# Reordered loads, and projection biases brought in as 128 copies, in an attention and expert-mixture block on eight cores

## The chip, the cores and the metric

The kernel runs on all 8 NeuronCores of one Trainium2 chip. Each core works on one image of the batch and no core speaks to another. The metric is the device time of one execution in microseconds (us), that of the slowest core; lower is better.

## The reference, cut to what matters

One block of a network on an array `x` of shape (8, 256, 32, 32), that is 1024 tokens of 256 channels for each core:

```python
def ref(x):
    u = ln_c(x)                                  # normalise over the 256 channels
    Q = elu(wq @ u + bq) + 1                     # 8 heads of 32
    K = elu(wk @ u + bk) + 1
    V = (wv @ u + bv) / L
    KV = einsum('bhld,bhlv->bhdv', K, V)
    Z = 1 / (einsum('bhld,bhd->bhl', Q, K.sum(-2)) + 1e-6)
    x = x + wo @ (einsum('bhld,bhdv,bhl->bhlv', Q, KV, Z) * L) + bo
    t = tokens(x); n = ln_t(t)                   # 1024 tokens of 256
    g = softmax(n @ W_gate + b_gate) - 0.25 * sigmoid(n @ W_thr + b_thr)
    w = where(g >= 0, g, 0); w = w / sum(w)
    return t + sum_e w[e] * (n @ W_exp[e] + b_exp[e])    # 8 experts of 256 x 256
```

The change concerns `bk` and `bq`, the biases of the key and query projections, and the order in which inputs arrive.

## The kernel before, in words

A core's 1024 tokens are 8 tiles of 128 tokens, taken in 4 pairs (`p` = 0 to 3). The input comes twice: channels first (`x_in`, "image p" of a pair, 256 KB, `load_image(p)`), which TensorE multiplies, and tokens first (`x_tok`, "tokens p" of a pair, 256 KB, `load_tokens(p)`), from which VectorE (DVE) takes mean and variance and which is normalised for the values. All arithmetic is in 32 bits.

**Loads.** Every input but one is loaded from SyncE's queue (SP), one DMA after another without a wait: wk, image 0, tokens 0, image 1, image 2, image 3, tokens 1, wq, tokens 2, the wide biases `b_og` (bo, b_gate, b_thr in 128 copies, 132.5 KB), tokens 3, expert biases, wv, its last row, expert columns group 0 and 1, wo, expert columns group 2 and 3. One 2 KB row with bk and bq goes over ScalarE's queue into the last row of `b_pad`, whose other 127 rows GpSimd (POOL) sets to zero.

**Order by hand.** Each engine has its own list of calls, in which it works strictly in order; engines wait for each other by semaphores. What matters here is the start:

- TensorE (PE): `warm_up`, `project_first_keys(0)`, `weight_means(0)`, `project_first_keys(1)`, `spread_biases`, `project_keys(1)`, `(2)`, `(3)`, `weight_means(1)`, `add_keys(0)`, `project_queries(0)`, `(1)`, `add_keys(1)` to `(3)`, `sum_keys`. `spread_biases` (L952) multiplies a square of ones with `b_pad`, so that all 128 partitions get both bias rows.
- DVE: `weight_pairs(0)`, `weights_in(0)` (L642, makes `k_w`), `input_stats(0)` (L658, L661; waits for tokens 0), `centre_keys` (L673), `keys_out(0)` (L684, multiplies by the deviation's inverse and adds the key bias), `input_stats(1)` (waits for tokens 1), `weight_pairs(1)`, `keys_map(0)` (L689), `input_stats(2)`, `weights_in(1)` (L642, makes `q_w`, waits for TensorE's `weight_means(1)`), `keys_out(1)`, `input_stats(3)`, `keys_map(1)`, ...
- ScalarE (ACT): `key_centres` (L487), `projection_biases` (L455, copies the spread biases plus 1 out of PSUM), `normalise(0)` (L492), `keys_exp(0)` (L499), `normalise(1)`, `output_bias` (L471), `keys_exp(1)`, `normalise(2)`, `keys_exp(2)`, `(3)`, `queries_exp(0)`, four `experts_high` (L481), `queries_exp(1)`, `experts_high(4)` (waits for expert columns group 2), ..., `products_out` (L513, writes `xk`).
- POOL: for each pair `scale_input(p)` (L317, L319, L322: the deviation's inverse and the shift, which ScalarE's `normalise(p)` waits for), between them `add_bias(0)` (L341); later the low parts of the expert columns (L347) and `dot_queries(1)` (L354).

`keys_exp(p)` reads what `keys_out(p)` wrote, and `keys_map(p)` reads what `keys_exp(p)` wrote.

Of the kernel before, what the change touches and what calls it, by code (L numbers as in the profile page):

```python
# [8 lines left out]
ACT = mybir.ActivationFunctionType  # L9
# [3 lines left out]
P = 128  # L13
C, SIDE = 256, 32
# [5 lines left out]
E = 8  # L20
# [14 lines left out]
FLAT = 2  # L35
B_COLS = 2 * C
B_ROW = P - 1
GATE_OPS = 8
# [27 lines left out]

def build(nc, x_cm, x_tm, wk, wq, wv, wv_last, wo, b_rows, b_wide, w_gated, b_exp, out):
    ctx = ExitStack()
    with ctx:
        def sb(name, shape, dt=F32):  # L70
            return ctx.enter_context(nc.sbuf_tensor(name, shape, dt))
# [4 lines left out]
        def sem(name):  # L76
            return ctx.enter_context(nc.semaphore(name))
# [4 lines left out]
        ident = sb("ident", [P, P])  # L82
        ones = sb("ones", [P, P])
        varied = sb("varied", [P, P], mybir.dt.int32)
# [12 lines left out]
        last_row = sb("last_row", [P, P])  # L97
        b_pad = sb("b_pad", [B_ROW + 1, B_COLS])
        b_kq1 = sb("b_kq1", [P, 2 * C])
        b_og = sb("b_og", [P, C + E + 1])  # L100
        b_o, b_g = b_og[:, 0:C], b_og[:, C:C + E + 1]
        bo_copy = sb("bo_copy", [P, C])
# [76 lines left out]
        p_tn, p_g = banks[6], banks[7]  # L179
        p_bkq = banks[6]  # L180
        p_ksum = banks[4][:, 0:C]
# [15 lines left out]
        ld_w = [sem("ld_wk"), sem("ld_wq")]  # L197
        ld_wv, ld_wo, ld_b, ld_be = (sem(n) for n in ("ld_wv", "ld_wo", "ld_b", "ld_be"))
        ld_og = sem("ld_og")
        ld_wv_last, wv_set = sem("ld_wv_last"), sem("wv_set")  # L200
# [3 lines left out]
        y_stored = sem("y_stored")  # L204
        const_set, ones_set, pad_set = sem("const_set"), sem("ones_set"), sem("pad_set")
# [3 lines left out]
        bias_spread, bias_set = sem("bias_spread"), sem("bias_set")  # L209
        be_hi_set, be_set, we_hi_set = sem("be_hi_set"), sem("be_set"), sem("we_hi_set")  # L210
# [36 lines left out]
        def _(sp):  # L247
            def load_image(p):
                sp.dma_start(x_in[:, p].rearrange("p k l -> p (k l)"), x_cm[p]).then_inc(cm_loaded[p], 16)
# [40 lines left out]
        def _(gp):  # L290
            gp.iota(varied[:, :], [[30011, P]], base=0x3F800000, channel_multiplier=34567).then_inc(varied_set, 1)
            gp.memset(b_pad[0:B_ROW, :], 0.0).then_inc(pad_set, 1)
            gp.memset(ident[:, :], 0.0).then_inc(const_set, 1)
# [43 lines left out]
            def add_bias(p):  # L337
                if p == 0:
                    gp.wait_ge(ld_og, 16)
# [109 lines left out]
        def _(act):  # L449
            act.dma_start(b_pad[B_ROW:B_ROW + 1, :], b_rows).then_inc(ld_b, 16)  # L450
            act.activation(first_exp[:, :], nc.const_aps.tensor(1.0, [P, 1], F32), ACT.Exp)

            def projection_biases():
                act.wait_ge(bias_spread, 1)
                act.activation(b_kq1[:, :], p_bkq[:, :], ACT.Identity, bias=1.0).then_inc(bias_set, 1)  # L455

# [12 lines left out]
            def output_bias():  # L469
                act.wait_ge(ld_og, 16)  # L470
                act.activation(bo_copy[:, :], b_o, ACT.Copy, scale=1.0 / C, accum_out=bo_mean[:, :]).then_inc(bo_mean_set, 1)  # L471
# [162 lines left out]
        def _(dve):  # L634
# [41 lines left out]
            def keys_out(p):  # L676
                if p == 0:
                    dve.wait_ge(bias_set, 1)
                    dve.wait_ge(k_centred, 2)
                dve.wait_ge(k_projected, 2 * p + 2)  # L680
                dve.wait_ge(rstd1_set, p + 1)
                for i in range(2):
                    t, at = 2 * p + i, slice(i * C, (i + 1) * C)
                    dve.scalar_tensor_tensor(k_banks[p][:, at], k_banks[p][:, at], rstd1[:, t:t + 1], b_kq1[:, 0:C],  # L684
                                             ALU.mult, ALU.add).then_inc(k_t_set, 1)
# [5 lines left out]

            def queries_in(p):
                dve.wait_ge(q_projected, 2 * p + 2)
                for i in range(2):
                    t, at = 2 * p + i, slice(i * C, (i + 1) * C)
                    dve.scalar_tensor_tensor(q_banks[p][:, at], q_banks[p][:, at], rstd1[:, t:t + 1],  # L696
                                             b_kq1[:, C:2 * C], ALU.mult, ALU.add).then_inc(q_t_set, 1)

# [70 lines left out]
            def gate_logits(t):  # L769
                i = t % 2  # L770
                if t == 0:
                    dve.wait_ge(ld_og, 16)
# [155 lines left out]
        def _(pe):  # L928
# [11 lines left out]
            def warm_up(n):  # L940
# [228 lines left out]
            project_first_keys(1)  # L1169
            spread_biases()  # L1170
            project_keys(1)
# [83 lines left out]
```

## Time and profile before

| | us |
|---|---|
| three runs, median (lowest to highest) | 92.89 (92.7 to 92.92) |
| the profiled execution, its own time | 93.76 |
| its span on the slowest core, core 1 | 91.9 |
| spans of the eight cores | 89.9 to 91.9 |
| TensorE busy on core 1 | 86.8 (94%) |
| DVE, ACT, POOL busy on core 1 | 69.8, 44.2, 62.0 |

A span runs from a core's first instruction to its last. The profiled execution takes 1.86 us more than its longest span, and 0.87 us more than the median of the runs. PEld is TensorE's load of the stationary operand, which overlaps its matmuls. "Idle before" in a row is the time that the engine stood still just before it, and the arrow names what ended it. A row with x2 or x24 merges that many instructions of one form; its duration reaches from the first one's start to the last one's end.

### The profile page before, as it was taken

What the parts mean: (1) busy time and instruction counts of PE and PEld (TensorE: products, weight loads), DVE (VectorE), ACT (ScalarE), POOL (GpSimd) and SP (SyncE); (2) the same over time, 40 slices, a digit from 0 to 9 for tenths busy, and PEclk for the clock granted to TensorE, in tenths of its full rate; (3) what the DMA queues carried; (4) which work ended last, traced back from release to release, by engine and by line L of the source; (5) the groups of instructions that cost most, each with busy time, mean ns of one, the idle gap of its engine ahead of it and who ended that gap; (6) DMA issues with size and microseconds to landing.
All of it is one profiled execution on the core that took longest, in us unless ns stands there. A gap on an engine that the chain in (4) does not pass through costs nothing.

```text
span 91.9 us, 1713 instructions; the slowest of 8 cores (89.9 to 91.9 us)
## 1 busy us (share of the span) xinstructions
PE 86.8 (94%) x472; PEld 75.0 (82%) x472; DVE 69.8 (76%) x229; ACT 44.2 (48%) x131; POOL 62.0 (67%) x125
## 2 busy tenths in 40 slices
PE   6996999999999999999999999999999999999940
PEld 6983888888788888898888898898899899888840
DVE  1116788999859699899797997895885975989860
ACT  4100746779976767541545355246266156353100
POOL 6600638999999999530689998689838549458600
PEclk9999999999999999999999999999999999999997
DMA  1769999896000000000000101002001001001021
GB/s 31 218 149 307 292 305 312 252 325 254 10 7 0 0 0 0 0 4 0 7 0 0 57 0 56 4 0 64 0 0 57 0 0 57 0 0 57 7 61 57
DMA packets 4379, 6.78 MB, mean 74 GB/s; under 512 B 433, under 2 KB 1809, under 8 KB 4370
## 3 DMA queue, kind: packets, MB, share of 16 engines
q1 hardware_dynamic: 4368, 6.67, 23.4%
q8 instruction: 4, 0.07, 0.3%
q14 instruction: 5, 0.04, 0.2%
q10 hardware_dynamic: 2, 0.00, 0.0%
HBM read 5.62 MB, written 1.05 MB: 73 GB/s over the span
## 4 chain that ended last, share of the span: by engine, by line
PE 72%; DVE 8%; DMA 7%; ACT 5%; issue 2%; SPq 1%; DVEq 0%
PE bank L931 63%; DMA x_in<-in_x_cm 7%; ACT we_hi L481 3%; DVE bank L684 2%; DVE acc_last L865 2%; PE bank L1030 2%; PE bank L1057 2%; ACT q_e L503 1%; PE bank L1124 1%; PE bank L1006 1%; PE bank L1015 1%; ACT wo_c L461 1%; DVE bank L696 1%; PE bank L1112 1%; PE bank L999 1%
## 5 line engine op out<-in xcount | busy, mean ns | idle before, releaser
L931 PE MATMUL bank<-we_hi,n_hi 128*128 128x512 f32 (+2 forms) x82 | 22.8, 359 | 0.0
L931 PE MATMUL bank<-we_hi,n_lo 128*128 128x512 f32 (+2 forms) x82 | 21.8, 347 | 0.0
L931 PE MATMUL bank<-we_lo,n_hi 128*128 128x512 f32 (+2 forms) x82 | 21.6, 345 | 0.0
L931 PEld LDWEIGHTS bank<-we_lo,n_hi 128*128 128x128 f32 x82 | 14.2, 188 | 2.1
L931 PEld LDWEIGHTS bank<-we_hi,n_lo 128*128 128x128 f32 x82 | 14.1, 188 | 2.1
L813 DVE SCALAR_TENSOR_TENSOR acc<-bank,w_scale,acc 128x256 f32<-128x256 f32 x28 | 13.5, 481 | 0.8 <-PE bank L931 0.4
L931 PEld LDWEIGHTS bank<-we_hi,n_hi 128*128 128x128 f32 x82 | 13.2, 189 | 1.0
L534 ACT ACTIVATE square<-x 128x256 f32<-128x256 f32 x8 | 3.4, 419 | 12.0 <-DVE x L750 12.0
L347 POOL TENSOR_TENSOR we_lo<-we_raw,we_hi 128x512 fp32r<-128x512 f32 (+1 forms) x6 | 8.9, 1510 | 0.1
L397 POOL TENSOR_TENSOR triple<-bias_sum,x_in 128x256 f32<-128x256 f32 x7 | 5.2, 737 | 5.3 <-ACT x_in L572 5.2
L539 ACT ACTIVATE n_hi<-bank 128x256 fp32r<-128x256 f32 x8 | 3.1, 386 | 9.7 <-PE bank L1057 9.7
L931 PE MATMUL bank<-q_w,x_in 128*128 128x256 f32 x32 | 7.7, 379 | 0.0
L993 PE MATMUL bank<-k_o,n 128*128 128x256 f32 x32 | 7.2, 379 | 0.0
L993 PEld LDWEIGHTS bank<-k_o,n 128*128 128x128 f32 x32 | 6.1, 190 | 0.8
L931 PEld LDWEIGHTS bank<-q_w,x_in 128*128 128x128 f32 x32 | 5.9, 190 | 0.7
L931 PEld LDWEIGHTS bank<-k_w,x_in 128*128 128x128 f32 x24 | 4.5, 190 | 2.1 <-issue 1.5
L931 PE MATMUL bank<-k_w,x_in 128*128 128x256 f32 x24 | 5.4, 382 | 0.7 <-DMA x_in<-in_x_cm 0.7
L385 POOL TENSOR_TENSOR pair_sum<-x_in 128x256 f32<-128x256 f32 x7 | 5.1, 735 | 1.2 <-ACT x_in L555 1.2
L402 POOL TENSOR_TENSOR y<-acc,triple 128x256 f32<-128x256 f32 x7 | 5.2, 736 | 1.0
L317 POOL TENSOR_SCALAR var<-stats 128x2 f32<-128x2 f32 x4 | 0.8, 211 | 7.2 <-DVE stats L661 7.0
L391 POOL TENSOR_TENSOR bias_sum<-pair_sum,x_in 128x256 f32<-128x256 f32 x7 | 5.2, 738 | 0.0
L341 POOL TENSOR_TENSOR x_res<-x_tok,b_og 128x512 f32<-128x512 f32 x4 | 5.1, 1285 | 0.0
(138 smaller groups left out, 193.2 us busy)
## 6 DMA issues: line engine op xcount, KB each, us to landing
we_raw<-in_w_gated SPq DMA_DIRECT2D x3, 512.0 KB, 11.4
x_in<-in_x_cm SPq DMA_DIRECT2D x4, 256.0 KB, 6.9
x_tok<-in_x_tm SPq DMA_DIRECT2D x4, 256.0 KB, 8.3
out_x<-y SPq DMA_DIRECT2D x8, 128.0 KB, 2.0
we_raw<-in_w_gated SPq DMA_DIRECT2D x1, 522.0 KB, 9.9
wkq_t<-in_wk SPq DMA_DIRECT2D x1, 256.0 KB, 2.7
wkq_t<-in_wq SPq DMA_DIRECT2D x1, 256.0 KB, 8.3
wv_t<-in_wv SPq DMA_DIRECT2D x1, 256.0 KB, 8.5
```

What stands on the lines that cost most here:

```text
L341: gp.tensor_tensor(x_res[:, pair(p)], x_tok[:, pair(p)], b_o.unsqueeze(1).to_broadcast([P, 2, C]), ALU.add).then_inc(x_res_set, 1)
L347: gp.tensor_tensor(we_lo[:, k, cols], we_raw[:, k, cols], f32(we_hi[:, k, cols]), ALU.subtract).then_inc(we_lo_gp, 1)
L385: gp.tensor_tensor(pair_sum[:, :], scaled[:, t % 2, 0], scaled[:, t % 2, 1], ALU.add).then_inc(pair_set, 1)
L391: gp.tensor_tensor(bias_sum[:, :], pair_sum[:, :], scaled7[:, t % 2], ALU.add).then_inc(bias_sum_set, 1)
L397: gp.tensor_tensor(triple[:, :], bias_sum[:, :], b_term[:, t % 2], ALU.add).then_inc(triple_set, 1)
L402: gp.tensor_tensor(y[:, t], acc[:, t % 2], triple[:, :], ALU.add).then_inc(y_set, 1)
L481: act.activation(we_hi[:, k, padded(GROUPS[g])], we_raw[:, k, padded(GROUPS[g])], ACT.Copy).then_inc(we_hi_set, 1)
L534: act.activation(square[:, :], x2[:, i], ACT.Square, accum_out=power[:, i:i + 1]).then_inc(power_set, 1)
L539: act.activation(flat(n2_hi[:, t % 2]), p_tn[:, 0:C], ACT.Copy).then_inc(n2_hi_set, 1)
L813: dve.scalar_tensor_tensor(acc[:, i], psum, w_scale[:, i, e:e + 1], acc[:, i] if base is None else base, ALU.mult, ALU.add).then_inc(acc_s ...
L931: m = pe.matmul(to, a, b, start=first and n == 0, stop=last and n == len(terms) - 1)
L993: last = pe.matmul(xk_banks[c][:, 0:C], n1[:, t, half(c)], k_o[:, t], start=t == 0, stop=t == TILES - 1)
```

## The change

1. `load_image(1)` is issued ahead of `load_tokens(0)`.
2. bk is loaded in 128 copies (128 KB) behind image 2, on SyncE's queue. bq joins the wide biases, which grow from 132.5 to 260.5 KB.
3. `spread_biases` on TensorE goes, and with it `ones` (a memset on DVE), `b_pad` (a memset on POOL) and the 2 KB load on ScalarE's queue.
4. ScalarE's one `projection_biases` (128 x 512 out of PSUM) becomes `key_bias` (128 x 256 out of SBUF) in its place, and `query_bias` (128 x 256) behind `output_bias`, so just ahead of `keys_exp(1)`. `queries_in(0)` on DVE now waits for the latter.

```diff
             load_projection(0, wk)
             load_image(0)
+            load_image(1)
             load_tokens(0)
-            load_image(1)
             load_image(2)
+            sp.dma_start(b_key_in[:, :], b_key).then_inc(ld_b_key, 16)
             load_image(3)
             load_tokens(1)
             load_projection(1, wq)
             load_tokens(2)
-            sp.dma_start(b_og[:, :], b_wide).then_inc(ld_og, 16)
+            sp.dma_start(b_wide_in[:, :], b_wide).then_inc(ld_wide, 16)
             load_tokens(3)
...
-            gp.memset(b_pad[0:B_ROW, :], 0.0).then_inc(pad_set, 1)
...
-            act.dma_start(b_pad[B_ROW:B_ROW + 1, :], b_rows).then_inc(ld_b, 16)
...
-            def projection_biases():
-                act.wait_ge(bias_spread, 1)
-                act.activation(b_kq1[:, :], p_bkq[:, :], ACT.Identity, bias=1.0).then_inc(bias_set, 1)
+            def key_bias():
+                act.wait_ge(ld_b_key, 16)
+                act.activation(b_k1[:, :], b_key_in[:, :], ACT.Identity, bias=1.0).then_inc(b_k_set, 1)
+
+            def query_bias():
+                act.wait_ge(ld_wide, 16)
+                act.activation(b_q1[:, :], b_q, ACT.Identity, bias=1.0).then_inc(b_q_set, 1)
...
             key_centres()
-            projection_biases()
+            key_bias()
             normalise(0)
             keys_exp(0)
             normalise(1)
             output_bias()
+            query_bias()
             keys_exp(1)
...
                 if p == 0:
-                    dve.wait_ge(bias_set, 1)
+                    dve.wait_ge(b_k_set, 1)
                     dve.wait_ge(k_centred, 2)
...
             def queries_in(p):
+                if p == 0:
+                    dve.wait_ge(b_q_set, 1)
                 dve.wait_ge(q_projected, 2 * p + 2)
...
             dve.memset(cen_n[:, :], -1.0 / C).then_inc(ones_set, 1)
-            dve.memset(ones[:, :], 1.0).then_inc(ones_set, 1)
...
-            def spread_biases():
-                pe.wait_ge(ones_set, 2)
-                pe.wait_ge(pad_set, 1)
-                pe.wait_ge(ld_b, 16)
-                pe.matmul(p_bkq[:, :], ones[0:B_ROW + 1, :], b_pad[:, :], start=True, stop=True).then_inc(bias_spread, 1)
...
             project_first_keys(1)
-            spread_biases()
             project_keys(1)
```

## Rows read from the trace of the kernel before

**Rows 1.** The cores' spans and granted clock, three of eight.

```profile
core 0: 91.7 us, clock 1.000
core 1: 91.9 us, clock 0.994
...
core 4: 91.3 us, clock 1.000
```

**Rows 2.** Core 1 by stretches: length, busy of PE, PEld, DVE, ACT, POOL, clock, DMA, GB/s.

```profile
9.00:14.20 5.20, 5.20 (x24) 4.61 (x25) 4.14 (x13) 3.00 (x6) 2.58 (x7) 1.00 1.00 299
14.20:25.40 11.20, 10.99 (x51) 9.32 (x50) 10.49 (x27) 9.53 (x22) 10.52 (x18) 1.00 0.69 225
```

**Rows 3.** The chain that ended last, core 1: start, duration, what.

```profile
2.23 6.62 DMA x_in<-in_x_cm
...
8.98 5.42 PE bank L931 x24
```

**Rows 4.** Core 1 in order of time, up to the query weights: start, duration, instruction.

```profile
7.26 1.02 PE L952 MATMUL bank<-b_pad,ones 128*128 128x512 f32 x2
...
8.12 0.75 DVE L658 BATCH_NORM_STATS2 sums<-x_tok 128x6 f32<-128x256 f32 x2 [0.77 <-DMA x_tok<-in_x_tm]
...
11.80 0.75 DVE L658 BATCH_NORM_STATS2 sums<-x_tok 128x6 f32<-128x256 f32 x2 [0.40 <-DMA x_tok<-in_x_tm]
...
14.55 1.09 ACT L492 ACTIVATE n<-x_tok,shift,rstd 128x255 f32<-128x255 f32 x2 [1.99 <-POOL shift L322]
...
14.87 0.76 DVE L642 TENSOR_TENSOR q_w<-bank,wkq_t 128x256 f32<-128x256 f32 x2 [0.32 <-PE bank L959]
```

**Rows 5.** Core 1 in order of time, from the output bias to the key products.

```profile
15.55 0.40 ACT L471 ACTIVATE bo_copy<-b_og 128x256 f32<-128x256 f32 x1
...
15.86 0.19 ACT L471 ACTIVATION_READ_ACCUMULATOR bo_copy<-b_og 128x1 f32 x1
...
16.45 0.69 ACT L499 ACTIVATE k_e<-bank,neg_one 128x512 f32<-128x512 f32 x1 [0.40 <-DVE bank L684]
...
17.20 0.66 DVE L689 SCALAR_TENSOR_TENSOR k_o<-k_e,bank 128x512 f32<-128x512 f32 x1
...
24.98 0.65 ACT L513 ACTIVATE xk<-bank 128x256 f32<-128x256 f32 x2
```

**Rows 6.** Core 0 in order of time.

```profile
8.23 0.74 DVE L658 BATCH_NORM_STATS2 sums<-x_tok 128x6 f32<-128x256 f32 x2
9.08 5.34 PE L931 MATMUL bank<-k_w,x_in 128*128 128x256 f32 x24
11.41 0.74 DVE L658 BATCH_NORM_STATS2 sums<-x_tok 128x6 f32<-128x256 f32 x2
...
16.47 0.69 ACT L499 ACTIVATE k_e<-bank,neg_one 128x512 f32<-128x512 f32 x1 [0.83 <-DVE bank L684]
...
24.98 0.66 ACT L513 ACTIVATE xk<-bank 128x256 f32<-128x256 f32 x2
```

**Rows 7.** Core 4: expert columns group 2, its issue and its time to landing.

```profile
L257 SPq DMA_DIRECT2D we_raw<-in_w_gated x1: 566/566/566, 10.7 to 10.7; - x1
...
DMA to landing us min/median/max: 11.8/11.8/11.8
```

**Rows 8.** Core 4 in order of time: the first reader of that group.

```profile
23.11 0.62 ACT L481 ACTIVATE we_hi<-we_raw 128x512 fp32r<-128x512 f32 x1
```

**Rows 9.** Core 0 in order of time, from the second dot of queries to the first gate product.

```profile
27.41 1.27 POOL L354 TENSOR_TENSOR q_dot<-q_o,k_sum 128x512 f32<-128x512 f32 x1
...
33.50 0.56 PE L931 MATMUL bank<-we_hi,n_hi 128*128 128x266 f32 x2
```

**Rows 10.** The same of core 1, with the scaled queries on DVE between.

```profile
27.59 1.26 POOL L354 TENSOR_TENSOR q_dot<-q_o,k_sum 128x512 f32<-128x512 f32 x1
...
28.59 0.82 DVE L733 TENSOR_TENSOR qz<-q_o,z 128x512 f32<-128x512 f32 x1
...
33.59 0.56 PE L931 MATMUL bank<-we_hi,n_hi 128*128 128x266 f32 x2
```

More of the change, by code:

```diff
@@ L35 @@
 FLAT = 2
-B_COLS = 2 * C
-B_ROW = P - 1
 GATE_OPS = 8
@@ L64, in padded, with build @@
     return slice(AHEAD + at.start, AHEAD + at.stop)
-def build(nc, x_cm, x_tm, wk, wq, wv, wv_last, wo, b_rows, b_wide, w_gated, b_exp, out):
+def build(nc, x_cm, x_tm, wk, wq, wv, wv_last, wo, b_key, b_wide, w_gated, b_exp, out):
     ctx = ExitStack()
@@ L82, in build @@
         ident = sb("ident", [P, P])
-        ones = sb("ones", [P, P])
         varied = sb("varied", [P, P], mybir.dt.int32)
@@ L97, in build @@
         last_row = sb("last_row", [P, P])
[L98 to L101, printed above, removed]
+        b_key_in = sb("b_key_in", [P, C])
+        b_wide_in = sb("b_wide_in", [P, 2 * C + E + 1])
+        b_k1, b_q1 = sb("b_k1", [P, C]), sb("b_q1", [P, C])
+        b_q, b_o, b_g = b_wide_in[:, 0:C], b_wide_in[:, C:2 * C], b_wide_in[:, 2 * C:2 * C + E + 1]
         bo_copy = sb("bo_copy", [P, C])
@@ L179, in build @@
         p_tn, p_g = banks[6], banks[7]
-        p_bkq = banks[6]
         p_ksum = banks[4][:, 0:C]
@@ L197, in build @@
         ld_w = [sem("ld_wk"), sem("ld_wq")]
-        ld_wv, ld_wo, ld_b, ld_be = (sem(n) for n in ("ld_wv", "ld_wo", "ld_b", "ld_be"))
-        ld_og = sem("ld_og")
+        ld_wv, ld_wo, ld_b_key, ld_be = (sem(n) for n in ("ld_wv", "ld_wo", "ld_b_key", "ld_be"))
+        ld_wide = sem("ld_wide")
         ld_wv_last, wv_set = sem("ld_wv_last"), sem("wv_set")
@@ L204, in build @@
         y_stored = sem("y_stored")
-        const_set, ones_set, pad_set = sem("const_set"), sem("ones_set"), sem("pad_set")
+        const_set, ones_set = sem("const_set"), sem("ones_set")
         varied_set, n1_gp = sem("varied_set"), sem("n1_gp")
@@ L208, in build @@
         wo_mean, wo_set, bo_mean_set = sem("wo_mean"), sem("wo_set"), sem("bo_mean_set")
-        bias_spread, bias_set = sem("bias_spread"), sem("bias_set")
+        b_k_set, b_q_set = sem("b_k_set"), sem("b_q_set")
         be_hi_set, be_set, we_hi_set = sem("be_hi_set"), sem("be_set"), sem("we_hi_set")
@@ L338, in add_bias @@
                 if p == 0:
-                    gp.wait_ge(ld_og, 16)
+                    gp.wait_ge(ld_wide, 16)
                 gp.wait_ge(tm_loaded[p], 16)
@@ L469, in output_bias @@
             def output_bias():
-                act.wait_ge(ld_og, 16)
+                act.wait_ge(ld_wide, 16)
                 act.activation(bo_copy[:, :], b_o, ACT.Copy, scale=1.0 / C, accum_out=bo_mean[:, :]).then_inc(bo_mean_set, 1)
@@ L683, in keys_out @@
                     t, at = 2 * p + i, slice(i * C, (i + 1) * C)
-                    dve.scalar_tensor_tensor(k_banks[p][:, at], k_banks[p][:, at], rstd1[:, t:t + 1], b_kq1[:, 0:C],
+                    dve.scalar_tensor_tensor(k_banks[p][:, at], k_banks[p][:, at], rstd1[:, t:t + 1], b_k1[:, :],
                                              ALU.mult, ALU.add).then_inc(k_t_set, 1)
@@ L696, in queries_in @@
                     dve.scalar_tensor_tensor(q_banks[p][:, at], q_banks[p][:, at], rstd1[:, t:t + 1],
-                                             b_kq1[:, C:2 * C], ALU.mult, ALU.add).then_inc(q_t_set, 1)
+                                             b_q1[:, :], ALU.mult, ALU.add).then_inc(q_t_set, 1)
             def queries_map(p):
@@ L771, in gate_logits @@
                 if t == 0:
-                    dve.wait_ge(ld_og, 16)
+                    dve.wait_ge(ld_wide, 16)
                 dve.wait_ge(gated, t + 1)
@@ L1215 @@
     x_cm, x_tm = _np.ascontiguousarray(x_cm), _np.ascontiguousarray(x_tm)
-    rows = _np.concatenate([given("L0_conv_bk"), given("L0_conv_bq")])
-    wide = _np.concatenate([given(name) for name in ("L0_conv_bo", "L0_ffn_b_gate", "L0_ffn_b_thr")])
+    wide = _np.concatenate([given(name) for name in ("L0_conv_bq", "L0_conv_bo", "L0_ffn_b_gate", "L0_ffn_b_thr")])
     w_exp = given("L0_ffn_W_exp")
@@ L1238 @@
         "wo": fold(given("L0_conv_wo").T),
-        "b_rows": _np.ascontiguousarray(rows.reshape(1, -1)),
+        "b_key": _np.ascontiguousarray(_np.broadcast_to(given("L0_conv_bk"), (P, C))),
         "b_wide": _np.ascontiguousarray(_np.broadcast_to(wide, (P, wide.shape[0]))),
```

## The prediction, made before the changed kernel ran

> **What bounds the kernel now.** I read the spans of the cores first [rows 1], then the stretches of the slowest core [rows 2], then its chain [rows 3], and last single engines at the start. The slowest core's chain runs from 2.23 us through the landing of image 1 at 2.23 + 6.62 = 8.85 us to TensorE, which starts `project_keys` at 8.98 [rows 3]. From there TensorE has no gap: it is busy for 5.20 of 5.20 us and for 10.99 of the next 11.20 [rows 2]. So at first sight image 1, and with it whatever lets TensorE start earlier, sets the time.
>
> The second look is at who else is nearly as late. In the stretch from 14.20 to 25.40 DVE is busy for 10.49 us, POOL for 10.52 and ScalarE for 9.53 of 11.20 [rows 2]: the four engines run in lockstep, and the one that is late paces the rest. I use one mark for that pace, the start of `keys_exp(1)` on ScalarE, at 16.45 on core 1 and 16.47 on core 0. From it to the copy of the key products it takes 24.98 − 16.45 = 8.53 us and 24.98 − 16.47 = 8.51 us on the two cores [rows 5, 6], so the rest follows the mark. Two paths lead to it:
>
> - *TensorE's*: `project_keys` starts, 24 products, the means, `q_w` on DVE, `keys_out(1)`, the mark. On core 1 16.45 − 8.98 = 7.47 us, on core 0 16.47 − 9.08 = 7.39 [rows 3, 5, 6]. This one decides now: DVE stood idle for 0.32 us for `q_w`, and ScalarE for 0.40 us ahead of the mark [rows 4, 5].
> - *The tokens'*: tokens 0 land, DVE takes their statistics and writes `keys_out(0)`, then the statistics of tokens 1, POOL's shift, `normalise(1)`, `output_bias`, the mark. On core 0, where nothing waits between, the statistics of tokens 1 start 11.41 − 8.23 = 3.18 us after those of tokens 0 [rows 6]. `normalise(1)` starts 14.55 − 11.80 = 2.75 us after those, and ScalarE is done with `output_bias` at 15.86 + 0.19 = 16.05 [rows 4, 5].
>
> **The change, part by part.** *The reorder.* As many bytes stand ahead of the fourth load as before, so I put tokens 0 where image 1 landed (8.85 on core 1) and image 1 where tokens 0 landed (DVE waited for them until 8.12 [rows 4]). TensorE's path gains 0.73 us by it, the tokens' path loses 0.73.
>
> *The bias matmuls.* They take 1.02 us [rows 4] and go. On core 1 they end at 8.28, before image 1 lands, and cost nothing; on core 0 the projections start at 9.08 right behind them, without a wait [rows 6], and could start up to 0.86 earlier (two starts of 0.43 us). What hides them otherwise is the wait for image 1. The memsets of `ones` and `b_pad` and the 2 KB load lie at the very start, ahead of any wait for inputs; I take them at nothing. If their cover were gone they would cost the start, not the mark.
>
> *TensorE's new path.* On core 1 it starts at about 8.22 and would give the mark at 8.22 + 7.47 = 15.69, 0.76 us earlier than now.
>
> *The key biases' load.* 128 KB more ahead of image 3 and tokens 1. On core 1 three loads of 256 KB (images 2 and 3, tokens 1) take from 8.85 to 11.80, so 0.98 us each and 0.49 us for 128 KB [rows 3, 4]; the bounds are 0 (the queue has air) and 0.98 (as a whole load). I take 0.49: tokens 1 at 12.29. The Trainium skill's page "DMA: Bandwidth & Descriptors", Specifications, has a limit of about 358 GB/s for a core's share of HBM. By that, my estimate for 128 KB is 0.37 us, and the sum below would be 0.12 us smaller on core 1.
>
> *Key bias on ScalarE.* 128 x 256 where there was 128 x 512, at the same place; `normalise(0)` behind it waits for POOL anyway. Its load should land about half a load behind image 2, near 10.3, and DVE wants the result at about 11.3. No gain and no loss; a loss if it lands over half a us later than that.
>
> *Query bias on ScalarE.* It has no row; the nearest of its size, `bo_copy`, takes 0.40 us and lets the next instruction start 0.31 later [rows 5]. Between 0.31 and 0.50 us (the copy itself with a slower start), I take 0.31. It stands directly ahead of the mark. Today the 0.40 us of idle time hides it; once the tokens' path decides, that idle time is gone and it counts in full. Behind it wait `keys_exp(1)`, `normalise(2)` and `keys_exp(2)` on ScalarE, and `keys_map(1)` on DVE, which starts at 17.20 right as the exponentials end at 17.14 [rows 5]. Its own load, now 260.5 KB, lands before `output_bias` wants it.
>
> *The tokens' new path.* From the statistics of tokens 1: 2.75 to `normalise(1)`, 16.05 − 14.55 − 0.09 of overlap = 1.41 to the end of `output_bias`, 0.31 for the query bias, 4.47 us in all. The statistics of tokens 1 start at the later of (tokens 0 + 0.03 + 3.18) and (tokens 1 + 0.01).
>
> - Core 1: the later of 8.88 + 3.18 = 12.06 and 12.30. The mark comes at 12.30 + 4.47 = 16.77, which is 0.32 us later than now.
> - A core that waits for the fourth load alone: that load + 3.21 + 4.47 = + 7.68, against 16.45 − 8.85 = 7.60 now: 0.08 us later.
> - Core 0, whose tokens 0 were not waited for: 11.41 + 4.47 = 15.88 against 16.47, which is 0.59 us earlier.
>
> *A cost behind the mark.* POOL follows DVE's statistics too, and will stand 0.2 to 0.3 us later against the mark than on core 0 now. Core 1 shows what that does: its `dot_queries(1)` starts 0.18 us later, the DVE product beside it takes 0.82 us, and the first gate product comes 33.59 − 24.98 = 8.61 us after the key products are copied, against 8.52 on core 0 [rows 5, 6, 9, 10]. So 0.09 us for all cores that don't pay it yet, 0 to 0.1 for core 1. The Trainium skill's page "SBUF — State Buffer", Who interferes with whom, has a DVE instruction with two SBUF inputs blocked until a GpSimd instruction that reads SBUF ends. By that the product would be held for the whole overlap and I would add 0.3 us instead of 0.09.
>
> *The later loads.* 256 KB more stand ahead of the expert columns, 0.98 us by the rate above. Group 2 lands on core 4 at 10.7 + 11.8 = 22.5, and is read at 23.11 [rows 7, 8]: 0.6 us of cover, so ScalarE would stand for 0.4. Core 4 has a span 0.6 us shorter than core 1's [rows 1], so this alone doesn't move the end.
>
> **The sum.** Core 1: + 0.32; the cores that wait for the fourth load: 0.08 + 0.09 = + 0.17; core 0: − 0.59 + 0.09 = − 0.50, perhaps − 0.4 where POOL holds back `keys_out(3)`. The slowest of eight is the one whose loads are late, so between + 0.17 and + 0.32. I take + 0.2. The profiled span would be 92.1 and the median 92.89 + 0.2 = 93.1.
>
> **The rivals.**
> *The gain comes through* (faster): the slowest core is one like core 0, where TensorE waits for the bias matmuls and not for image 1. For it: core 0 is only 0.2 us behind core 1 [rows 1]. Against it: in this profile the slowest core waits for image 1. It decides if the statistics of tokens 1 start before 11.9 us, since 11.9 + 4.47 + 0.09 is core 1's mark of now. Time: 92.89 − 0.4 = 92.5.
> *The later loads decide* (slower): expert columns group 2 lands behind ScalarE's want of it on a slow core too. On core 4 the cover is gone at 0.6 us of delay, and it passes core 1 at 0.6 more; if 256 KB cost twice 0.98, ScalarE stands for 1.96 − 0.6 = 1.36 us there, its span is 91.3 + 1.36 = 92.7, and the time is 92.89 + 0.8 = 93.7.
> *The key biases' load is late*: `keys_out(0)` on DVE waits for it, and everything of the tokens' path with it; landing 0.5 us too late gives 93.3 to 93.5.
> *No net change*: the slowest core is one with + 0.08 and without POOL's cost; 92.95.
>
> **How the numbers follow.** My forecast with its neighbour of no net change has 0.62 (92.9 to 93.25), the gain 0.20, later loads 0.10, late key biases 0.08. A measurement here tells 0.3% (0.28 us) from no change, so "same" is 92.61 to 93.17. Faster: 0.18 of the gain's 0.20. Same: 0.02, and 0.45 of the forecast's 0.62. Slower: its other 0.17, and both slower rivals, 0.35. The range reaches from the gain, 92.5, to the late biases, 93.5; alone, the forecast has 92.9 to 93.25.
>
> **What the changed profile would show.** Right: TensorE's `project_keys` starts 0.7 to 1.0 us earlier and then stops for DVE, ahead of `weight_means(1)` or `add_keys(0)`; DVE has no idle time ahead of `q_w`, but waits longer for tokens 0; the query bias stands directly ahead of `keys_exp(1)` and ScalarE has no idle time between them; the mark lies at 16.5 to 16.8 on the slowest core. Wrong: a mark before 16.3 there; a wait of ScalarE for expert columns; tokens 1 later than 12.6; tokens 0 landing earlier than the fourth place would have it.

## The result, and the profile after

The changed kernel takes 93.62 us (median of 8 runs, 93.22 to 93.9), the kernel before 93.0 us in the runs beside them. The ratio is 1.0076, with a 95% interval of [1.005, 1.0103]: slower by 0.7 us, where 93.1 us and a range to 93.5 had been forecast. Two later comparisons of the same kernels on other chips gave 1.0047 [1.0029, 1.0064] and 1.0053 [1.0025, 1.008], so that the loss is 0.4 to 0.7 us. Every ratio compares executions in the faster of two states that the program has; the profiles of *reorder_only* and *residual_behind* are of executions in the slower one, so single cores are read there and not the time.

The profiled execution took 93.40 us. Its cores come first; core 4 has the longest span and answers to core 1 in [rows 1].

```profile
core 3: 90.4 us, clock 1.000
core 4: 91.5 us, clock 1.000
```

These 91.5 us are not to be set against the 91.9 of [rows 1]. The profiled execution of before was 0.8 us over its timed ones, and the time from the first gate product to the end was up to 58.3 us on its cores, because the last store landed up to 2.44 us after its issue; here it is 57.6 to 57.7, with 1.72 to 1.83 us for that store. From the first gate product to the start of the last `y` both kernels take 54.95 to 54.99 us on every core. So everything that the change does lies ahead of the first gate product, and is compared up to there.

The chain that ended last, core 4, as shares of the span by line (the page's fourth part):

```profile
PE bank L932 57%; DMA x_tok<-in_x_tm 7%; ACT we_hi L480 3%; POOL rstd L315 2%; DVE acc_last L867 2%; PE bank L1025 2%; PE bank L1052 2%; DVE sums L658 2%; ACT q_e L502 1%; POOL x_res L337 1%; POOL shift L318 1%; PE bank L1119 1%; PE bank L1001 1%; PE bank L1010 1%; SPq L245 1%
```

Image 1, where the chain of [rows 3] began, is gone from it; tokens 0 have its place, and POOL has come in with `rstd`, `x_res` and `shift`. By stretches of core 4 (columns as in [rows 2]):

```profile
9.00:14.20 5.20, 5.10 (x24) 3.88 (x22) 4.52 (x15) 2.81 (x6) 2.40 (x6) 1.00 1.01 325
14.20:25.40 11.20, 10.86 (x48) 8.90 (x48) 10.86 (x28) 9.43 (x22) 10.32 (x18) 1.00 0.69 224
```

Against core 1 of before, DVE is busy for 10.86 instead of 10.49 of 11.20 us in the second stretch, and TensorE for 0.13 us less. Core 4 in order of time, up to the mark (columns as in [rows 4]):

```profile
7.97 5.45 PE L932 MATMUL bank<-k_w,x_in 128*128 128x256 f32 x24
...
8.89 0.75 DVE L658 BATCH_NORM_STATS2 sums<-x_tok 128x6 f32<-128x256 f32 x2 [0.97 <-DMA x_tok<-in_x_tm]
...
10.55 0.41 ACT L450 ACTIVATE b_k<-b_key_in 128x256 f32<-128x256 f32 x1
...
12.07 0.74 DVE L658 BATCH_NORM_STATS2 sums<-x_tok 128x6 f32<-128x256 f32 x2
...
14.85 0.72 DVE L642 TENSOR_TENSOR q_w<-bank,wkq_t 128x256 f32<-128x256 f32 x2
...
16.21 0.40 ACT L454 ACTIVATE b_q<-b_wide_in 128x256 f32<-128x256 f32 x1
...
16.52 0.66 ACT L498 ACTIVATE k_e<-bank,neg_one 128x512 f32<-128x512 f32 x1
```

TensorE starts 0.9 us before tokens 0 are there; DVE waits 0.97 us for them and then has no idle time over 0.1 us, not ahead of `q_w` either; the query bias stands right ahead of the mark. Tokens 0, the fourth load, land at 8.87, so the mark comes 7.65 us behind them, where 7.68 was worked out. Behind the mark the same core shows what was not worked out:

```profile
16.54 1.28 POOL L337 TENSOR_TENSOR x_res<-x_tok,b_wide_in 128x512 f32<-128x512 f32 x1
...
18.19 0.70 POOL L315 TENSOR_TENSOR rstd<-var,neg_half 128x2 f32<-128x2 f32 x1
...
18.99 0.88 DVE L684 SCALAR_TENSOR_TENSOR bank<-bank,rstd,b_k 128x256 f32<-128x256 f32 x2 [0.16 <-POOL rstd L315]
...
25.26 0.64 ACT L512 ACTIVATE xk<-bank 128x256 f32<-128x256 f32 x2
...
27.93 1.27 POOL L350 TENSOR_TENSOR q_dot<-q_o,k_sum 128x512 f32<-128x512 f32 x1
...
28.87 0.88 DVE L735 TENSOR_TENSOR qz<-q_o,z 128x512 f32<-128x512 f32 x1
...
33.93 0.56 PE L932 MATMUL bank<-we_hi,n_hi 128*128 128x266 f32 x2
```

Before the change, core 1 and then core 0 had:

```profile
16.17 1.27 POOL L341 TENSOR_TENSOR x_res<-x_tok,b_og 128x512 f32<-128x512 f32 x1
...
15.87 1.27 POOL L341 TENSOR_TENSOR x_res<-x_tok,b_og 128x512 f32<-128x512 f32 x1
```

POOL's `add_bias(0)` (`x_res`) starts with the mark; before, it started 0.28 us ahead of it on core 1 and 0.60 us ahead on core 0. `scale_input(3)` is queued behind it, so its `rstd` ends at 18.89 and `keys_out(3)` waits. The key products are copied 25.26 − 16.52 = 8.74 us behind the mark. Later `qz` takes 0.88 us beside POOL's `q_dot`, and the first gate product comes 33.93 − 25.26 = 8.67 us behind the copy. For the cores that wait for their fourth load alone:

| | before | changed | forecast change | measured change |
|---|---|---|---|---|
| fourth load to mark | 7.60 | 7.65 | + 0.08 | + 0.05 |
| mark to copy of key products | 8.51 | 8.74 | } + 0.09 | + 0.23 |
| copy to first gate product | 8.52 | 8.67 | } | + 0.15 |
| sum | 24.63 | 25.06 | + 0.17 | + 0.43 |

Five of the eight cores of this profile are such cores (mark 7.65 to 7.67 us behind the fourth load). In the two later profiles of the changed kernel there are one and two; on the others tokens 1 come later than the fourth load allows for, and the mark stands 7.7 to 8.7 us behind it.

### The profile page after: what moved, and what is told of

Read it like the earlier page. It is cut to its first block, busy times and chain, and to the rows that moved or that the text cites. A ratio compares the mean times of both kernels' runs of the same rounds, so it can differ in the third digit from the quotient of the medians.

```text
span 91.5 us, 1708 instructions; the slowest of 8 cores (90.4 to 91.5 us)
## 1 busy us (share of the span) xinstructions
PE 87.3 (95%) x470; PEld 74.6 (82%) x470; DVE 69.9 (76%) x228; ACT 44.1 (48%) x132; POOL 61.4 (67%) x124
## 4 chain that ended last, share of the span: by engine, by line
PE 66%; DVE 7%; DMA 7%; ACT 7%; POOL 5%; issue 2%; SPq 1%; DVEq 0%; POOLq 0%
PE bank L932 57%; DMA x_tok<-in_x_tm 7%; ACT we_hi L480 3%; POOL rstd L315 2%; DVE acc_last L867 2%; PE bank L1025 2%; PE bank L1052 2%; DVE sums L658 2%; ACT q_e L502 1%; POOL x_res L337 1%; POOL shift L318 1%; PE bank L1119 1%; PE bank L1001 1%; PE bank L1010 1%; SPq L245 1%
## 5 line engine op out<-in xcount | busy, mean ns | idle before, releaser
L337 POOL TENSOR_TENSOR x_res<-x_tok,b_wide_in 128x512 f32<-128x512 f32 x4 | 5.2, 1288 | 0.0
## 6 DMA issues: line engine op xcount, KB each, us to landing
b_wide_in<-in_b_wide SPq DMA_DIRECT2D x1, 260.5 KB, 8.1
```

## The experiments

Theory (of POOL): the two terms behind the mark, 0.23 and 0.15 us, make the loss; both come from POOL's lateness against the mark, which comes with the reorder. Rivals are the extra bytes ahead of tokens 1 (load theory) and the query bias copy ahead of the mark. "Mark", "copy" and "gate" below mean the points of the table. Line numbers shift where an edit adds lines.

**One part alone.** Three kernels of one comparison. *reorder_only* is the kernel before with the two loads exchanged:

```
             load_image(0)
-            load_tokens(0)
             load_image(1)
+            load_tokens(0)
```

> The kernel before with one edit: image 1 is issued ahead of tokens 0; the bias matmuls, the 2 KB load and the one bias copy stay. Mark: the start of the second pair's key exponential; in the changed kernel it comes 7.65 us after the fourth load, keys_out(3) on DVE waits for POOL's deviation, the key products are copied 8.74 us after the mark and the first gate product starts 8.66 us after that (7.60, 8.51 and 8.52 before). POOL theory: what slows is that POOL's residual add (1.28 us) stands ahead of the fourth pair's statistics and the whole token path now starts from the fourth load. Then this kernel has the same loss without any of the bias edits: 8.7 to 8.75 and 8.6 to 8.7 us in the two stretches, 93.3 to 93.5 us, ratio 1.003 to 1.006. Rival, the query bias ahead of the mark (0.31 us on ScalarE) is the loss: this kernel doesn't have it and stays at 93.0. Rival, the 256 KB more: also 93.0.

Measured: 1.0059 [1.0009, 1.011]. Core 3 in order of time:

```profile
16.57 0.69 ACT L499 ACTIVATE k_e<-bank,neg_one 128x512 f32<-128x512 f32 x1
16.73 1.27 POOL L341 TENSOR_TENSOR x_res<-x_tok,b_og 128x512 f32<-128x512 f32 x1
...
19.17 0.89 DVE L684 SCALAR_TENSOR_TENSOR bank<-bank,rstd,b_kq 128x256 f32<-128x256 f32 x2 [0.26 <-POOL rstd L319]
...
25.44 0.65 ACT L513 ACTIVATE xk<-bank 128x256 f32<-128x256 f32 x2
```

POOL is later still (0.16 behind the mark), the wait is 0.26, the copy comes 8.87 behind the mark, the gate 8.67 behind the copy. The mark itself comes at 7.54, since no query bias stands ahead of it: 7.54 + 8.87 + 8.67 = 25.08, where the full change has 25.06. Seven of the eight cores agree within 0.03 us. So the reorder alone makes the whole of the table's loss, in the trace; its ratio has too wide an interval to say as much.

*biases_only* is the changed kernel with the two loads back in the order of before.

> The changed kernel with tokens 0 issued ahead of image 1 again; the 128 copies, the missing bias matmuls and the query bias stay. POOL theory: tokens 0 come third, so POOL has its deviations early again; DVE waits for nothing at keys_out(3), the stretch from mark to key products is 8.51 to 8.6 and the time is that of before or a little less on cores where TensorE waited for the bias matmuls: 92.8 to 93.1. Query bias as the loss: it stands ahead of the mark here too, but costs only where the token path decides; this rival says 93.3 or more. 256 KB more as the loss: 93.4 to 93.6, all of it stays.

Measured: 1.0035 [1.0014, 1.0056]; the POOL theory had expected no loss. Tokens 1 land at 11.45 on the mean of the cores, against 10.63 in *reorder_only* on the same chip, and on most cores the mark now follows them by 4.5 to 4.7 us, 7.9 to 8.4 behind the fourth load. The copy comes 8.64 to 9.26 behind the mark. DVE waits for POOL's `rstd` on three cores (0.15 to 0.25 us), and ScalarE for expert columns on cores 1 and 2 (0.26 and 0.24 us). The key bias is late too, on five cores, by up to 0.64 us. Core 1:

```profile
9.86 0.88 DVE L684 SCALAR_TENSOR_TENSOR bank<-bank,rstd,b_k 128x256 f32<-128x256 f32 x2 [0.64 <-ACT b_k L450]
```

DVE then still waits for tokens 1, so this one is covered. So a late POOL doesn't need the reorder; here it comes with late tokens 1. The bias part has a price of its own, part of which hides behind the reorder's in the full change, and the intervals of the two parts overlap: the times alone do not say which costs more.

*query_bias_later* is the changed kernel with the copy behind `normalise(2)`:

```
             output_bias()
-            query_bias()
             keys_exp(1)
             normalise(2)
+            query_bias()
```

> The changed kernel, with query_bias moved behind keys_exp(1) and normalise(2), where ScalarE stands idle for 0.7 us. Query bias as the loss: the mark comes 0.25 to 0.3 us earlier and the time falls by as much, to 93.3. POOL theory: the mark comes 0.1 us earlier only (7.55 us after the fourth load, DVE's path decides), and since keys_out(3) waits for POOL anyway the key products are copied at the same time as before the edit; the time stays at 93.5 to 93.65.

Measured: 1.0058 [1.0028, 1.0087]. The mark comes 0.12 us earlier (7.53), the wait for POOL's `rstd` grows to 0.27 and the copy comes 8.87 behind the mark: the key products are there at the same time. The query bias is not the loss.

**More bytes.** *key_bias_twice* is the changed kernel with a second load of 128 KB, which nobody reads, behind the first; *after_again* is the changed kernel beside it.

```
             sp.dma_start(b_key_in[:, :], b_key).then_inc(ld_b_key, 16)
+            sp.dma_start(b_key_spare[:, :], b_key).then_inc(ld_b_spare, 16)
```

> The changed kernel, with the 128 KB of key biases loaded a second time (into a spare tile) right behind the first. Load theory: tokens 1 land 0.4 to 0.65 us later; since the statistics of tokens 1 can start 3.2 us after the fourth load and tokens 1 now land 2.9 us after it on the mean, some 0.3 us come on top of the changed kernel: ratio to before 1.009 to 1.012, and the mark follows tokens 1 by 4.5 us on most cores. POOL theory alone, with loads at no cost: as the changed kernel.

> The changed kernel once more, to be compared with the next three on the same chip. All theories: 93.6 to 93.9, ratio to before 1.005 to 1.01. Mark 7.65 us after the fourth load, key products 8.74 us behind it, first gate product 8.66 us behind those.

Measured: 1.0089 [1.0067, 1.0111] against 1.0047 [1.0029, 1.0064]. Core 7 of *key_bias_twice*:

```profile
12.39 0.75 DVE L662 BATCH_NORM_STATS2 sums<-x_tok 128x6 f32<-128x256 f32 x2 [1.45 <-DMA x_tok<-in_x_tm]
...
16.85 0.67 ACT L502 ACTIVATE k_e<-bank,neg_one 128x512 f32<-128x512 f32 x1
```

DVE stands 1.45 us for tokens 1, and the mark comes 4.46 behind their statistics, as the prediction's 4.47. Tokens 1 land at 11.94 on the mean of the cores instead of 11.11: 0.83 us for 128 KB, as in the pair above (0.82), where 0.49 was taken. These are single executions. Three profiles of the changed kernel alone have 11.00, 11.11 and 11.54, and before has 10.92; on the chip of the pair above, the four kernels with the key biases' load have 11.15 to 11.45 and the one without 10.63, so 0.5 to 0.8 us. In the changed kernel most of it is covered, as the tokens' path has 3.2 us from tokens 0 to these statistics anyway. The Trainium skill's page "DMA: Bandwidth & Descriptors", Specifications, has about 358 GB/s for a core's share, by which I had estimated 0.37 us; both pairs measured more than twice that, and the measurement decides.

**POOL's order mended.** In *half_residual* `add_bias(0)` is cut in two, one tile on each side of `scale_input(3)`; in *residual_behind* all of it stands behind.

```
             scale_input(2)
-            add_bias(0)
+            add_bias_tile(0)
             scale_input(3)
+            add_bias_tile(1)
```

> The changed kernel, with POOL's residual add of pair 0 cut into two tiles, one ahead of scale_input(3) and one behind it. POOL theory: the deviation of pair 3 is ready before DVE wants it, the stretch from the mark to the key products falls from 8.74 to 8.5 to 8.6 us, and the time by 0.15 to 0.25 us against the changed kernel's 93.6, so 93.35 to 93.45, ratio to before about 1.004. Query bias or bytes as the loss: nothing moves, 93.6.

> The changed kernel, with POOL's whole add_bias(0) moved behind scale_input(3). POOL theory: the deviation of pair 3 is ready when DVE wants it, keys_out(3) doesn't wait, and the stretch from the mark to the key products falls from 8.74 to 8.51 us. POOL itself ends up 0.2 to 0.7 us later, so the first gate product may come later than 8.66. Net 0 to 0.25 us less than the changed kernel. Port theory: POOL's first piece of low expert columns now starts after DVE's first has ended (it took 0.75 us, POOL comes 0.8 us behind its start), so DVE isn't held for 4.6 us as with the halved add; if it is held, the time is 96 again and the order of starts isn't what decides. Rival, query bias as the loss: no change against the changed kernel.

Measured: 1.0342 [1.0284, 1.04] and 1.0155 [1.0104, 1.0206]. In both DVE's wait for POOL's `rstd` is gone on all eight cores. The copy came 8.48 to 8.51 behind the mark on three and on five of them, as expected, and later, up to 9.72, on the others. But the times were 3.4 and 1.6% above those of before. Core 7 of *half_residual*:

```profile
22.19 0.74 POOL L331 TENSOR_TENSOR wv_t<-wv_t,wv_rep 127x256 f32<-127x256 f32 x1
...
22.57 4.64 DVE L659 TENSOR_TENSOR we_lo<-we_raw,we_hi 128x522 fp32r<-128x522 f32 x1
...
22.89 3.76 POOL L349 TENSOR_TENSOR we_lo<-we_raw,we_hi 128x522 fp32r<-128x522 f32 x3
```

DVE's `experts_low(0)`, 0.75 us in the changed kernel, takes 4.64 us. It met POOL in `value_weights` and was let in only when POOL's next three instructions were done too: POOL ends at 26.65 and DVE at 27.21. TensorE then stood for 1.90 us (first row below), and in the stretch behind it the granted clock was 0.82 (the seventh column from the stretch's length on):

```profile
29.48 1.92 PE L1017 MATMUL bank<-wo_c,kv 128*128 128x258 f32 x4 [1.90 <-ACT k_sum L514]
```

```profile
28.50:38.00 9.50, 8.52 (x37) 6.99 (x38) 7.07 (x18) 5.38 (x13) 6.66 (x7) 0.82 0.01 3
```

That is partly the level of 1.2 GHz; four products of 258 columns took 1.92 us there instead of 1.03.

Three kernels tried to keep DVE out of that meeting: *low_behind* has `experts_low(0)` behind `queries_map(1)` on DVE, *half_residual_low_behind* both edits, and *reorder_half_low_behind* both on top of *reorder_only*.

```
-            experts_low(0)
             queries_map(1)
+            experts_low(0)
             experts_low(2)
```

> The changed kernel with one more edit: DVE's first expert subtraction experts_low(0) stands behind queries_map(1) instead of ahead of it, so that it starts some 0.7 us later against POOL's three pieces. It is the control of the two kernels beside it. POOL theory: nothing changes ahead of it, so the copy of the key products stays 8.7 us behind the mark (start of keys_exp(1)); DVE has some 0.9 us of idle time ahead of its q_dot, and if the subtraction costs at most 0.9 more beside POOL, the first gate product stays 8.6 to 8.7 behind the copy and the time is that of the changed kernel, 1.005 to 1.009 of before. Lock-out theory (DVE held for as long as POOL's pieces run back to back, whoever starts first): if it holds here, the subtraction takes over 3 us on most cores and the time is 2 us or more above before.

> The changed kernel with add_bias(0) on POOL cut in two tiles, one ahead of scale_input(3) and one behind, and with DVE's experts_low(0) behind queries_map(1). Without the second edit this kernel lost 3% because DVE's subtraction took 4.64 us beside POOL's pieces. POOL theory: keys_out(3) no longer waits, the copy of the key products comes 8.5 us behind the mark, 0.23 us earlier than in the changed kernel; if DVE is not held, the ratio to before is 0.2 to 0.3% under that of the kernel beside it that has the DVE edit alone, at 1.002 to 1.006. Rival (the wait for POOL is no cause, something paces the engines anyway): the two kernels have the same time. Lock-out as above would show as a subtraction over 3 us.

> The kernel before with image 1 loaded ahead of tokens 0, add_bias(0) cut in two tiles around scale_input(3), and DVE's experts_low(0) behind queries_map(1); the biases stay as before, spread by TensorE, and no 128 KB load is added. The reorder alone measured 1.0059 of before. POOL theory: of its 0.42 us the wait of 0.23 goes, and 0 to 0.14 of the product of DVE beside POOL's; the ratio is 1.000 to 1.004. If the reorder costs by itself in another way, the ratio stays at 1.005 or more although the copy of the key products comes 8.5 us behind the mark. Under 0.998 would mean that the gain of the change can be had, and nothing I hold expects it.

Measured: 1.012 [1.0083, 1.0157], 1.0161 [1.0117, 1.0205], 1.024 [1.0172, 1.0309]. In the last two the copy is at 8.48 to 8.51 again on twelve of sixteen cores, but DVE met POOL's run later, and on six cores of each it was passed over again: `experts_low(0)` takes 3.1 to 3.3 us, as the lock-out theory had it, and the gate comes 10.0 to 10.4 us behind the copy. So these two can't show what the earlier copy is worth in time. *low_behind* has no such case; its core 0:

```profile
23.01 4.23 POOL L343 TENSOR_TENSOR we_lo<-we_raw,we_hi 128x522 fp32r<-128x522 f32 x3
...
24.40 3.38 DVE L652 TENSOR_TENSOR we_lo<-we_raw,we_hi 128x522 fp32r<-128x522 f32 x2
```

Each subtraction waits for the end of one of POOL's and takes 1.7 us. The expectation that 0.9 us of idle time would cover it failed: the gate comes 9.9 us behind the copy.

In *half_residual_apart* POOL's run is opened instead: `experts_low(1)` stands ahead of `value_weights()`.

> The changed kernel with add_bias(0) cut in two tiles around scale_input(3), and with POOL's experts_low(1) ahead of value_weights() instead of behind it, so that POOL's three subtractions no longer stand back to back where DVE's experts_low(0) starts (DVE's order is that of the changed kernel). POOL theory: the copy of the key products comes 8.5 us behind the mark, 0.23 us earlier than in the changed kernel, and if DVE's subtraction stays under 2 us, the gate product 8.6 to 8.7 behind the copy; the ratio to before is 1.002 to 1.006. Lock-out theory (what holds DVE is a run of POOL instructions with no gap, met some way in or a little ahead of its start): the wv_t pieces are subtractions with two inputs too, so that the hold may simply move to them; a DVE subtraction of 2 us or more and a ratio over 1.012 say that it does.

Measured: 1.0095 [1.0062, 1.0127], over the 1.002 to 1.006 expected. The copy is at 8.49 on all eight cores and the subtraction takes 1.22, but POOL is later at its `q_dot`. Core 1:

```profile
28.17 1.27 POOL L356 TENSOR_TENSOR q_dot<-q_o,k_sum 128x512 f32<-128x512 f32 x1
28.55 1.44 DVE L742 TENSOR_TENSOR qz<-q_o,z 128x512 f32<-128x512 f32 x1
```

`qz` ends 0.55 us after POOL's product, the gate is at 9.32, 0.65 later than in the changed kernel. A gain of 0.25 is shown in its place and lost at the next meeting of the two engines.

**The second term by itself.** In *short_piece* POOL's `experts_low(4)` is cut to 256 of 512 columns; the low part of one expert's weights is left out (zeroed at the start), so that POOL's `q_dot` is over in time. *apart_short_piece* adds the edits of *half_residual_apart*. *after_third* is the changed kernel beside them.

```
             k, cols = PIECES[n][0], padded(GROUPS[PIECES[n][1]])
+            if n == 4:
+                cols = slice(cols.start, cols.start + C)
```

> The changed kernel with POOL's fourth... third subtraction, experts_low(4), cut to its first 256 of 512 columns; the other 256 columns of that piece are set to zero at the start and so the low part of one expert's weights is left out. Its only use is that POOL reaches dot_queries(1) some 0.6 us earlier and is done with it before DVE's qz starts. Port theory (DVE's qz, 0.88 us beside POOL's product, is what makes the gate 0.14 later): qz takes 0.69 us, the first gate product comes 8.45 to 8.55 us behind the copy of the key products instead of 8.67, the copy itself stays 8.7 behind the mark, and the ratio to before falls 0.15 to 0.2% under the changed kernel's of the same job. Rival (the 0.14 comes from something else that is late, the products of TensorE or ScalarE's work): the gate stays 8.6 to 8.7 behind the copy although qz is short.

> The changed kernel with all three edits: add_bias(0) cut in two tiles around scale_input(3), POOL's experts_low(1) ahead of value_weights(), and experts_low(4) cut to 256 of 512 columns (the low part of one expert's weights left out). POOL theory with port theory: copy of the key products 8.49 behind the mark, gate 8.5 to 8.7 behind the copy (8.5 if qz takes 0.69 us), so the mark alone is left of the reorder's loss, + 0.05, beside the 128 KB load; the ratio to before is 0.999 to 1.004. If it stays at 1.005 or over, more than these three terms is lost.

> The changed kernel as it is, for comparison with the two kernels beside it. 1.004 to 1.009 of before; the copy of the key products 8.7 behind the mark, the gate 8.67 behind the copy.

Measured: 1.0049 [1.002, 1.0078], 1.0047 [1.0024, 1.0071], and 1.0053 [1.0025, 1.008] for the changed kernel. Core 4 of *short_piece*:

```profile
24.95 0.64 ACT L514 ACTIVATE xk<-bank 128x256 f32<-128x256 f32 x2
...
28.55 0.69 DVE L737 TENSOR_TENSOR qz<-q_o,z 128x512 f32<-128x512 f32 x1
...
33.47 0.56 PE L936 MATMUL bank<-we_hi,n_hi 128*128 128x266 f32 x2
...
88.11 0.48 DVE L869 SCALAR_TENSOR_TENSOR acc_last<-bank,w_scale,acc_last 128x256 f32<-128x256 f32 x1 [0.24 <-DVE acc_last L869]
```

`qz` is back at 0.69 and the gate comes 8.52 behind the copy on all eight cores: the second term is `qz` beside POOL. Yet the time did not fall by the 0.15 to 0.2% that were expected. The last row shows why: DVE has 0.24 us of idle time among its last sums, behind its own instruction. Gate to last `y` is 55.08 to 55.16 us on all cores of these two kernels, against 54.95 to 54.99. Both have one DVE instruction more than the changed kernel, a memset at the start. In *apart_short_even* POOL does that memset:

```
-            dve.memset(f32(we_lo[:, 0, spare.start + C:spare.stop]), 0.0)
+            gp.memset(f32(we_lo[:, 0, spare.start + C:spare.stop]), 0.0)
```

> apart_short_piece with the memset of the left-out columns on POOL instead of DVE, so that DVE has one instruction fewer. In apart_short_piece and short_piece (and in half_spread), each with one DVE instruction more than the kernels before and changed, the time from the first gate product to the last y was 55.12 us instead of 54.97, with 0.24 us of idle time of DVE behind its own acc_last that nothing explains. Theory of position (it hangs on where DVE's instructions lie): the stretch is 54.97 again, copy of the key products 8.49 behind the mark, gate 8.7 to 8.8 behind the copy, and the ratio to before is 0.0015 under apart_short_piece's, 1.002 to 1.004. Rival (an earlier gate is itself given back by the end): the stretch stays at 55.12 and the ratio at 1.004 to 1.006.

Measured: the stretch is 54.92 to 54.98 again, the copy is at 8.49, the gate at 8.78; mark to last `y` is 72.2 us, against 72.4 in the changed kernel and 72.0 in the one before. The ratio is 1.0041 [1.0007, 1.0076], a little over the 1.002 to 1.004 expected, with an interval too wide to tell the two apart. So the steps are shown in the trace, and the gain of both together is too small for the times to show: 72.4 − 72.2 = 0.2 us, as 0.25 are won at the copy and the gate still comes 0.1 late.

**Another way to have fewer spread biases.** *half_spread* has the loads in the order of before; TensorE spreads the key bias alone (128x256), and the query bias comes with the wide ones and is copied behind `normalise(2)`. *half_spread_even* is the same with the memset of `ones` on POOL, so with one DVE instruction fewer.

```
-B_COLS = 2 * C
+B_COLS = C
```

> The kernel before, its order of loads kept. TensorE spreads only bk (128 x 256, two starts fewer, 0.43 us), bq comes with the wide biases behind tokens 2 and is raised by one on ScalarE in the idle time ahead of keys_exp(2). No load is added ahead of tokens 1 and pair 0's tokens stay third. POOL theory: mark, key products and gate product as before (8.51 and 8.52) and 0 to 0.4 us earlier on cores where TensorE waited for the bias matmuls: 0 to 0.2 us faster than before, ratio 0.998 to 1.0. Theory that the wider load of wide biases costs by itself: 1.002 to 1.004, by a wait of ScalarE for expert columns.

> half_spread (loads in the order of before, TensorE spreads the key bias alone, query bias with the wide ones and copied behind normalise(2)) with the memset of ones on POOL, so that DVE has one instruction fewer. The candidate for a version as good as before or better. Theory of position: gate to last y 54.97 instead of 55.13, mark to copy 8.51, copy to gate 8.52, and the ratio to before is 0.998 to 1.001 where half_spread had 1.0019. Rival: the stretch stays at 55.13 and the ratio is 1.000 to 1.004.

Measured: 1.0019 [0.9998, 1.0041], with gate to last `y` at 55.12 to 55.15; and 0.9987 [0.9963, 1.0012], with 54.92 to 54.98. Core 5 of the second:

```profile
8.67 5.42 PE L939 MATMUL bank<-k_w,x_in 128*128 128x256 f32 x24 [0.70 <-DMA x_in<-in_x_cm]
...
16.14 0.69 ACT L505 ACTIVATE k_e<-bank,neg_one 128x512 f32<-128x512 f32 x1 [0.83 <-DVE bank L691]
...
24.64 0.66 ACT L519 ACTIVATE xk<-bank 128x256 f32<-128x256 f32 x2
...
33.16 0.56 PE L939 MATMUL bank<-we_hi,n_hi 128*128 128x266 f32 x2
```

The fourth load lands at 8.53, so these are 7.60 + 8.50 + 8.52 us, the sums of before. Halving TensorE's bias matmuls frees it only to wait 0.70 us for image 1. It is the best kernel of the study, and cannot be told from before.

## Why the prediction was wrong

*What bounds the kernel, and the change of path*: right. TensorE was waiting for the fourth load, the tokens' path took over, and the rows of the slowest core ahead of the mark came as forecast: TensorE's early start and its stop for DVE ahead of `add_keys(0)` (only 0.09 us), no idle time ahead of `q_w`, the query bias directly ahead of the mark, 7.65 for 7.68, the mark at 16.52 within 16.5 to 16.8.

*The bias matmuls cost nothing on the path*: right for cores like core 1; *half_spread_even* and *reorder_only*, which keeps them, say the same. *The query bias at 0.31*: right in size, and without effect on the end (*query_bias_later*).

*The key biases' load at 0.49*: probably too small. Two pairs of single executions have 0.82 and 0.83 on the mean landing of tokens 1, the wider comparison 0.5 to 0.8. On cores that wait for the fourth load alone it stays covered; it adds to the others, and may be the rest between the 0.43 us of the table and the 0.4 to 0.7 of the times. That share was not isolated.

*A cost behind the mark, 0.09*: this is the step that failed. It measured 0.23 + 0.15 = 0.38 us. That POOL would be late against the mark was forecast rightly, but not by how much: 0.2 to 0.3 us against core 0 were forecast, and `x_res` stands 0.62 us later against the mark than there (0.30 later than on core 1). The prediction's own terms had it: the mark follows the statistics of tokens 1, which POOL works from, by 5.06 us on core 0, and was to follow them by 4.47. And the lateness was priced only by its last consequence. The nearer one was named for core 0 alone ("perhaps − 0.4 where POOL holds back `keys_out(3)`") and left out of the sum of all others: `add_bias(0)` stands ahead of `scale_input(3)` on POOL. In the seven kernels that change that order DVE's wait for `rstd` is on none of 56 cores, and the copy is at 8.48 to 8.51 on 41 of them. On core 1 of before, from which I took my price, POOL was still in time, 0.28 us ahead of the mark. That the earlier copy would be worth its 0.23 us in time is not shown: in each of these kernels something further down took back all or part of it. For `qz` I took 0.09 from core 1 [rows 5, 6, 9, 10], where the overlap with POOL's product was 0.26 us; it grew to 0.33, and the cost with it.

The page "SBUF — State Buffer" of the Trainium skill, Who interferes with whom, has the mechanism of this second term: the engine that comes second is blocked, not slowed, until the other's instruction ends. The trace agrees: `qz` ends 0.55 us after POOL's product at 0.33 and at 0.89 us of overlap alike, and 0.14 us of overlap are free, since the product takes 0.69 anyway. The 0.3 us that I had worked out from the rule left out this head start; 0.19 was measured on `qz` and 0.15 at the gate. In *half_residual* DVE was blocked for three of POOL's instructions beyond the one that it had met; there the measurement decides.

*The rivals*: the gain did not come through. The key biases were there in time on the slowest core (`b_k` at 10.55 without a wait), and late in *biases_only*. The later loads did show, as one of the prediction's signs of being wrong, on core 0 of the changed profile:

```profile
23.11 0.63 ACT L480 ACTIVATE we_hi<-we_raw 128x512 fp32r<-128x512 f32 x1 [0.17 <-DMA we_raw<-in_w_gated]
```

The copy comes 8.92 us behind the mark there, but the gate only 8.52 behind the copy, since `qz` no longer meets POOL: 17.44 us in all, against 17.41 on core 4. So this is not the loss, and that the measured 93.62 us lie next to that rival's 93.7 is chance. The range ended at 93.5, the late key biases, and the one rival beyond it was a late load too; none had an engine off the path holding up the one on it.

## What to carry to other kernels

When a path grows later against one engine and not another, walk the queue of every engine that follows it and ask of each instruction who reads its result next; price the first reader, not the last. Freeing the engine that a trace shows as the bound is worth only the distance to the next path, here nothing, as DVE and POOL ran in lockstep with it. An edit that mends one wait moves the meeting points of DVE and POOL further down, so compare the points behind it before you trust its gain.

## What the runs showed of the hardware

In three meetings a DVE instruction with two inputs in SBUF that met a POOL instruction ended 0.55 us after it (`qz`: 29.20 and 29.75, 29.44 and 29.99; the subtraction: 26.65 and 27.21). Usually it is let in at the next boundary. In *half_residual* DVE was passed over on five cores and in *residual_behind* on two, for the three or four POOL instructions that followed back to back, and took 4.6 to 5.4 us instead of 0.7. In the two kernels with both edits it was passed over on six cores each, for two more of POOL's, and took 3.1 to 3.3 us. Core 5 of *half_residual* was let in at the first boundary after the same start against POOL within 0.05 us. What decides this stays open.

In three kernels DVE pauses 0.24 us near its end, and the kernel is 0.15 us longer for it. They are the three whose DVE stream is 320 instructions long in the trace, waits for semaphores counted; in all sixteen others it is 319. In *short_piece* and *apart_short_piece* the one more is a memset at the start, in *half_spread* a wait. Moving a memset to POOL took the pause away in two. Why is not known; a difference of 0.15% between two kernels of unequal length says nothing of the edit until that is looked at.
